# Moving the eighth mask of each batch from VectorE to GpSimd in a graph-attention and expert-layer kernel

## The chip, the cores and the metric

One core of a Trainium2 chip runs the whole program. The metric is the device time of one execution in microseconds (us), as the median of several runs. The engines are TensorE (PE, with PEld for its weight loads), VectorE (DVE), ScalarE (ACT), GpSimd (POOL) and SyncE (SP, which here only issues DMAs). Each engine runs its own list of instructions in order, and semaphores tie the lists together.

## The reference

The inputs are 4096 rows of 128 features and an adjacency matrix of 4096 x 4096 integers. What matters here is the attention over the neighbours and what follows it:

```python
x = x + _L0_gnn_ref(_layernorm(x), adj, ...)     # graph attention
    e = h @ a_att[:F_] + (h @ a_att[F_:]).T
    att = jnp.where(adj > 0, e, MASK_FILL)
    att = jax.nn.softmax(att, axis=1)
    h_prime = att @ h
    emb = jax.nn.elu(h_prime)                    # then hyperbolic maps, sigmoid
x = x + _L0_ffn_ref(_layernorm(x)[None], ...)[0] # top 2 of 8 experts, gelu
```

Since the softmax weight of an edge depends, up to a factor of the row, on the neighbour alone, `att @ h` becomes a product of a matrix of zeros and ones (`adj > 0`) with weighted rows `g`, divided by the same product with the weights. The comparison `adj > 0` of all 16.8 million integers is the mask that this study is about.

## The kernel before, in words

The 4096 rows are handled in 8 batches of 512 (`NB` = 8, `GB` = 4 blocks of 128). A batch needs 4 x 4096 columns of the adjacency matrix; they come as 8 pieces (`NP` = 8) of 128 x 2048 int32, 1 MB each. Piece n = 8b + q lands in one of six buffers, `raw[n % 6]`; SP issues the load of piece n only after the mask of piece n - 6 is made (`masked(sp, n - RAWS)`), in the order of n.

A mask is the piece turned into 0.0 and 1.0 in fp32r, in `mask[:, q, :]`, of which there are eight. DVE makes seven of the eight of a batch (`make_mask`, L979), ACT the fourth (`act_mask`, q = 3, two passes of 1.9 us). `mask[:, q]` may be written again when TensorE has finished the half of the batch before that reads it: the semaphore `s_at` counts halves, and q = 4 to 7 of batch b wait for `s_at` = 2b, the end of batch b - 1.

TensorE's `attend(b, h, ...)` (L558) does 32 matmuls of 128 x 512 for each half h: half 0 reads masks 0 to 3, half 1 masks 4 to 7. Between the parts of them stand the small products of earlier batches. In `batch(b)` with c = b - 1 these are: 8 matmuls of half 0, `rows_of_sums(c)` (L580, L581), `turn(c-3)` (L596), 16 of half 0, `gate(c-3)` (L602), the last 8 of half 0, the first 16 of half 1, `places(c-3)` (L610, L613), the last 16 of half 1.

Everything after the attention is elementwise work in a fixed order. DVE's list in `batch(b)`: masks 4, 5 with `norm_scale` between, `divide(c)` (L1189), mask 6, `exp_bound` (L1219), mask 7, `elu(c)` (L1196), `exp_root` (L1224 to L1228), `log_bounds(c)` (L1201 to L1203), `choice1` (L1270 to L1281), mask 0 of the next batch, `log_roots` (L949 to L1210), `choice2` (L1286 to L1290, whose last output is `both`), mask 1, `residual` (L1239), mask 2, `gate_weights`, `place` (to L1313, which writes `slot`), `variance` (to L1254). ACT's list in a batch: `evict` (L771, L772), `deviation`, `sigmoid` (L801 to L809, with two table loads), `elu_exp` (L787 to L791), `square_y` (L796), `normalise` (L815), `gate_exp`, `log_roots`, mask 3 (L840, L842).

GpSimd makes constants at the start and then has one job in this stage: for batch b it waits until `place(b)` on DVE has written `slot`, issues one small instruction (`pass_wait`, L470) and eight indirect DMAs (L485) that scatter the rows of the batch to the experts' regions. `place(b)` stands in the lists of batch b + 4, so GpSimd does nothing before batch 4. From about 275 us on the experts run over 72 tiles of rows, and the results are gathered and added.

Of the kernel before, what the change touches and what calls it, by code (L numbers as in the profile page):

```python
# [12 lines left out]
ALU = mybir.AluOpType  # L13
# [7 lines left out]
GB = 4  # L21
NB = NT // GB
# [24 lines left out]
NP = 2 * GB  # L47
QW = GB * P
RAWS = 6
PIECES = NB * NP  # L50
# [4 lines left out]
NGC = NT // GCH  # L55
UNIT_AT = NT - 1
AQ = 3

PARTS = 2
PART = F32R  # L60
# [24 lines left out]
def gnn_moe_kernel(nc, x_rows, xT_in, adjT, wg_in, wgT_in, wa_in, waT_in, a2_in, gate_in, bg_in, w1_in, b1_in, w2_in, b2_in, out):  # L85
# [4 lines left out]
    with ExitStack() as ctx:  # L90
# [3 lines left out]
        def sem(name):  # L94
            return ctx.enter_context(nc.semaphore(name))
# [13 lines left out]
        raw = at("raw", [P, RAWS, PW], I32, RAW)  # L109
        mask = at("mask", [P, NP, PW], PART, MASK)  # L110
# [102 lines left out]
        s_adj = [sem(f"adj_in{i}") for i in range(RAWS)]  # L213
# [42 lines left out]
        s_mask = sem("mask_ready")  # L256
        s_mka = sem("act_mask_ready")
        s_mks = sem("act_mask_first_pass")
        s_at = sem("halves_done")
        s_ev = sem("sums_evicted")  # L260
        s_po = sem("sums_turned")
# [57 lines left out]
        def masked(eng, n):  # L319

            b, q = n // NP, n % NP
            if b >= 1 and q == AQ:
                eng.wait_ge(s_mka, b)
            else:
                eng.wait_ge(s_mask, n + 1 - max(0, b - 1) - (b >= 1 and q > AQ))

        block = ctx.enter_context(nc.Block())

# [2 lines left out]
        def _(sp):  # L331
# [51 lines left out]
                    masked(sp, n - RAWS)  # L383
                    sp.dma_start(raw[:, n % RAWS, :], piece(n)).then_inc(s_adj[n % RAWS], 16)

            masked(sp, PIECES - 3)
            masked(sp, PIECES - NP + AQ)
            sp.dma_start(w1, w1_in).then_inc(s_w, 16)
            masked(sp, PIECES - 1)
            sp.dma_start(w2, w2_in).then_inc(s_w, 16)  # L390
# [43 lines left out]
        @block.gpsimd  # L434
        def _(pool):
            st = Steps(pool, s_pc)
            st.did(pool.memset(ident[:], 0.0))
            st.did(pool.memset(ones[:], 1.0))
            st.did(pool.memset(onesb[:], 1.0))
            st.did(pool.memset(nhalf[:], -HALF_LN_SCALE))  # L440
            st.did(pool.memset(hsum[:, D:G], float(N)))
            st.did(pool.memset(spare, 0.0))
            st.did(pool.iota(ia[:, 0:NT], pattern=[[1, NT]], base=0, channel_multiplier=NT))
            st.settle()
            pool.affine_select(out=ident[:], in_=ident[:], compare_op=ALU.not_equal, fill=1.0,
                               base=0, pattern=[[-1, P]], channel_multiplier=1).then_inc(s_const, 1)

            st.did(pool.affine_select(out=ltri[:], in_=onesb[:], compare_op=ALU.is_gt, fill=0.0,
                                      base=0, pattern=[[1, P]], channel_multiplier=-1))
            st.did(pool.tensor_copy(tokid[:], ia[:, 0:NT]))  # L450
            st.settle()
            st.step(pool.iota(ia[:, 0:SLOTS], pattern=[[1, SLOTS]], base=0, channel_multiplier=0))
            st.did(pool.tensor_copy(slotno[:], ia[:, 0:SLOTS]))
            st.did(pool.tensor_copy(iota8[:], ia[:, 0:E]))
            st.settle()
            st.step(pool.iota(ia[:, 0:E], pattern=[[REGION, E]], base=0, channel_multiplier=0))
            st.did(pool.tensor_copy(region0[:], ia[:, 0:E]))
            st.did(pool.tensor_copy(run[:], ia[:, 0:E]))
            st.settle()

            st.step(pool.iota(ia[:, 0:SPARE], pattern=[[P, SPARE]], base=TOP * N + E * P, channel_multiplier=1))
            st.step(pool.tensor_copy(spare[:, :, D + 1], ia[:, 0:SPARE]))
            st.step(pool.iota(ia[:, 0:E], pattern=[[P, E]], base=TOP * N, channel_multiplier=1))
            pool.tensor_copy(padid[:], ia[:, 0:E]).then_inc(s_const, 1)
            pool.wait_ge(s_const, 2)
            pool.dma_start(disp[E * REGION:, :].rearrange("(e p) r -> p e r", p=P), spare).then_inc(s_spare, 16)

            def pass_wait(i, done):

                pool.tensor_tensor(out=still[:, i:i + 1], in0=nhalf[:], in1=nhalf[:], op=ALU.add).then_inc(done, 1)  # L470

            def padding_rows():
                pool.wait_ge(s_at, 2 * NB)
                st.step(pool.memset(pad, 0.0))
                pool.tensor_copy(pad[:, :, D + 1], padid[:]).then_inc(s_padz, 1)

            for b in range(NB):
                if b == NB - 3:
                    padding_rows()
                pool.wait_ge(s_sl, b + 1)  # L480
                pass_wait(4 + b % XR, s_sp)
                for c in range(TOP):
                    for k in range(GB):
                        i = c * GB + k
                        pool.indirect_dma_start(disp, bass.IndirectOffsetOnAxis(slot[:, b % XR, i:i + 1], axis=0),  # L485
                                                xrow[:, b % XR, k, c, :], None).then_inc(s_sc[b % XR], 16)
            with pool.Fori(0, SLOTS // 4) as o:
                for j in range(4):
                    s = 4 * o + j
                    pool.wait_ge(s_ys, s + 1)  # L490
                    pool.wait_ge(s_yi, s + 1)
                    pass_wait(j, s_yp)
                    pool.indirect_dma_start(planes, bass.IndirectOffsetOnAxis(yid[:, j:j + 1], axis=0),  # L493
                                            ys[:, j, :], None).then_inc(s_yo[j], 16)
# [3 lines left out]
        def _(pe):  # L498
# [46 lines left out]
            def attend(b, h, par, first, last, wait_sums=False):  # L545

                edges = mask[:, GB * h:GB * (h + 1), :].rearrange("p k (a i) -> p a k i", a=HALF)
                if first == 0:
                    if h == 0:
                        pe.wait_ge(s_mka, b)  # L550
                        pe.wait_ge(s_mask, NP + (NP - 1) * (b - 1) + AQ)
                    else:
                        pe.wait_ge(s_mask, NP + (NP - 1) * b)
                    if wait_sums:
                        pe.wait_ge(s_ev, b - 1)
                for a in range(first, last):
                    for k in range(PARTS):
                        m = mmul(ps[par][:], g[:, k, HALF * h + a, :], edges[:, a],  # L558
                                 start=(h == 0 and a == 0 and k == 0), stop=(h == 1 and a == HALF - 1 and k == PARTS - 1))
                if last == HALF:  # L560
                    m.then_inc(s_at, 1)
# [142 lines left out]
        def _(act):  # L704
# [131 lines left out]
            def act_mask(b):  # L836
                n = NP * b + AQ
                act.wait_ge(s_adj[n % RAWS], 16 * (n // RAWS + 1))
# [104 lines left out]
        def _(v):  # L943
# [29 lines left out]
            def make_mask(b, q, first=False):  # L973

                n = NP * b + q
                v.wait_ge(s_adj[n % RAWS], 16 * (n // RAWS + 1))
                if not first:
                    v.wait_ge(s_at, 2 * b + (q // GB - 1))
                TS(mask[:, q, :], raw[:, n % RAWS, :], 0, None, ALU.is_gt).then_inc(s_mask, 1)  # L979
# [345 lines left out]
            def batch(b):  # L1325

                c = b - 1
                lst = log_steps(c)
                if c >= 1:
                    est = exp_steps(c - 1)  # L1330
                if c >= 3:
                    cst = choice_steps(c - 3)
                make_mask(b, 4)
                if c >= 2:
                    norm_scale(c - 2)
                make_mask(b, 5)
                divide(c)
                make_mask(b, 6)
                if c >= 1:
                    exp_bound(c - 1)  # L1340
                make_mask(b, 7)
                elu(c)
                if c >= 1:
                    exp_root(c - 1, est)
                log_bounds(c, lst)
                if c >= 3:
                    choice1(c - 3, cst)
                if b < NB - 1:
                    make_mask(b + 1, 0)
                log_roots(c, lst)  # L1350
                if c >= 3:
                    choice2(c - 3, cst)
                if b < NB - 1:
                    make_mask(b + 1, 1)
                if c >= 1:
                    residual(c - 1, est)
                    assert est.n == EC
                log_scale(c)
                if b < NB - 1:
                    make_mask(b + 1, 2)  # L1360
                if c >= 3:
                    gate_weights(c - 3, cst)
                    place(c - 3)
                if c >= 1:
                    variance(c - 1)
                assert lst.n == EB and (c < 3 or cst.n == CHO)
# [25 lines left out]
            l, m, n, o = NB - 1, NB - 2, NB - 3, NB - 4  # L1392
# [161 lines left out]
```

## Time and profile before

| what | value |
|---|---|
| time, median of 3 runs | 445.88 us (442.53 to 445.88) |
| time of the profiled execution | 448.36 us |
| its span in the trace | 446.5 us |
| mean granted TensorE clock | 0.859 |
| busy in the span | PE 76%, PEld 66%, DVE 65%, ACT 61%, POOL 38% |
| attention stage (first half of batch 0 to the end of batch 7) | 49.4 to 215.4 us |
| lengths of batches 1 to 7, from the end of one to the end of the next | 18.2, 19.5, 19.1, 23.9, 25.4, 23.8, 20.7 us |
| end of the routing, and experts | 215.4 to 275 us, and 275 to 446.5 us |

Busy shares are means over stages that have different limits; what one instruction is worth is read in its own stage, from the waits there. The end of a batch is taken here where ACT begins to evict its sums (L771). Granted clocks are shares of TensorE's full 2.4 GHz; 0.5 is its lower level of 1.2 GHz.

### The profile page before, as it was taken

The page shows a single profiled execution, that of the slowest core. Times are in us where ns is not written, and L with a number is a line of the kernel's source. Part 1 is how long each engine was busy: PE and PEld are TensorE (multiplying, and loading weights), DVE is VectorE, ACT ScalarE, POOL GpSimd, SP SyncE. Part 2 cuts the span into 40 slices and gives each one's busy share as a digit, 9 for nine tenths or more (in the row PEclk, how much of TensorE's full clock was granted, in tenths as well). Part 3 has the DMA queues.
Part 4 walks back from the last instruction along what each step waited for, and adds up shares of the span by engine and source line. Part 5 has one row for each costly group of instructions (what it writes and reads, how often), then busy time and mean ns, then how long its engine had stood idle before and what let it go on. Part 6 is the DMA issues. An engine that isn't in the chain of part 4 may idle for free.

```text
span 446.5 us, 9344 instructions
## 1 busy us (share of the span) xinstructions
PE 337.5 (76%) x2213; PEld 296.9 (66%) x2213; DVE 289.2 (65%) x1218; ACT 273.7 (61%) x891; POOL 169.7 (38%) x243
## 2 busy tenths in 40 slices
PE   0824999999899979898830230899999999999600
PEld 0722777787678857777620220899999999999600
DVE  0698955567768787695667866266666666666335
ACT  1362744878887876877645010587888878888500
POOL 4000000000000726254677365066666667666700
PEclk9985999989979988989755555699999999999955
DMA  4999979999999999958211012122222222222189
GB/s 90 382 421 421 408 305 426 421 421 422 421 421 382 369 392 382 371 179 366 84 54 42 24 51 84 46 73 74 61 74 69 71 66 76 67 69 66 43 268 302
DMA packets 34497, 97.82 MB, mean 219 GB/s; under 512 B 5922, under 2 KB 20512, under 8 KB 26016
## 3 DMA queue, kind: packets, MB, share of 16 engines
q1 hardware_dynamic: 29968, 87.94, 52.4%
q0 software_dynamic: 4496, 9.52, 6.0%
q8 instruction: 12, 0.20, 0.2%
q14 instruction: 21, 0.17, 0.1%
HBM read 85.29 MB, written 12.14 MB: 218 GB/s over the span
## 4 chain that ended last, share of the span: by engine, by line
PE 54%; DVE 15%; ACT 13%; DMA 5%; issue 5%; POOL 3%; SPq 3%; POOLq 0%; DVEq 0%
PE ps L665 15%; PE ps L674 14%; PE ps L558 12%; PE ps L570 3%; POOL disp L485 3%; DMA x<-in_x_rows 2%; DVE mask L979 2%; PE ps L525 2%; PE ps L656 2%; PE ps L581 2%; PE ps L580 2%; ACT te L804 1%; ACT sqj L796 1%; ACT L809 1%; ACT L801 1%
## 5 line engine op out<-in xcount | busy, mean ns | idle before, releaser
L558 PE MATMUL ps<-mask,g 128*128 128x512 f32 x448 | 115.5, 418 | 2.1 <-ACT mask L842 2.1
L558 PEld LDWEIGHTS ps<-mask,g 128*128 128x128 f32 x448 | 89.2, 203 | 22.1 <-ACT mask L842 2.5
L470 POOL TENSOR_TENSOR still<-nhalf 128x1 f32<-128x1 f32 x80 | 17.7, 222 | 221.8 <-DVE slot L1313 176.2
L901 ACT ACTIVATE hT<-ps,b1c 128x128 f32<-128x128 f32 x288 | 81.8, 374 | 2.9 <-PE ps L665 2.6
L665 PE MATMUL ps<-xsT,w1c 128*128 128x128 f32 x576 | 78.8, 282 | 0.0
L493 POOL DMA_INDIRECT planes<-ys,yid x72 | 74.2, 1031 | 12.1 <-issue 11.5
L485 POOL DMA_INDIRECT disp<-xrow,slot x64 | 71.3, 1115 | 18.3 <-issue 18.2
L674 PE MATMUL ps<-w2c,hT 128*128 128x128 f32 x576 | 75.8, 275 | 0.0
L979 DVE TENSOR_SCALAR mask<-raw 128x2048 fp32r<-128x2048 int32 x57 | 69.1, 1220 | 6.1 <-PE ps L558 3.7
L665 PEld LDWEIGHTS ps<-xsT,w1c 128*128 128x128 f32 x576 | 72.4, 197 | 0.2
L674 PEld LDWEIGHTS ps<-w2c,hT 128*128 128x128 f32 x576 | 70.0, 192 | 0.0
L1472 DVE TENSOR_SCALAR w1c<-w 128x512 f32 x72 | 31.2, 434 | 44.6 <-issue 33.5
L911 ACT ACTIVATE ys<-ya,xs 128x128 f32<-128x128 f32 x72 | 29.5, 409 | 24.3 <-DVE ya L1487 23.3
L1478 DVE TENSOR_SCALAR w2c<-w 128x512 f32 x72 | 31.7, 441 | 9.3 <-PE ps L674 8.8
L656 PE MATMUL ps<-ident,xs 128*128 128x128 f32 x72 | 20.3, 282 | 16.6 <-DMA xs<-disp 16.6
L917 ACT ACTIVATE xsT<-ps 128x128 f32<-128x128 f32 x72 | 21.8, 303 | 17.1 <-PE ps L656 17.1
L596 PE MATMUL ps<-ident,xrow 128*128 128x128 f32 x32 | 7.2, 363 | 21.7 <-DVE xrow L1371 21.7
L1487 DVE TENSOR_TENSOR ya<-ps,b2c 128x128 f32<-128x128 f32 x72 | 20.3, 282 | 3.5 <-PE ps L674 3.5
L715 ACT ACTIVATE bv<-bv 128x4 f32<-128x4 f32 (+1 forms) x40 | 7.9, 197 | 22.9 <-DVE bv L1209 11.7
L656 PEld LDWEIGHTS ps<-ident,xs 128*128 128x128 f32 x72 | 10.6, 147 | 17.0 <-issue 16.2
L596 PEld LDWEIGHTS ps<-ident,xrow 128*128 128x128 f32 x32 | 4.5, 176 | 22.4 <-DVE xrow L1371 21.9
L728 ACT ACTIVATE sqj<-ps 128x127 bf16<-128x127 f32 x32 | 8.3, 290 | 16.7 <-DVE vec L970 16.7
(223 smaller groups left out, 522.9 us busy)
## 6 DMA issues: line engine op xcount, KB each, us to landing
raw<-in_adjT SPq DMA_DIRECT2D x64, 1024.0 KB, 8.9
xs<-disp SPq DMA_DIRECT2D x72, 65.0 KB
w<-in_w SPq DMA_DIRECT2D x2, 2048.0 KB, 9.9
yplane<-planes SPq DMA_DIRECT2D x16, 256.0 KB, 6.0
x<-in_x_rows SPq DMA_DIRECT2D x4, 512.0 KB, 9.0
xT<-in_xT SPq DMA_DIRECT2D x4, 512.0 KB, 9.4
out<-x SPq DMA_DIRECT2D x8, 256.0 KB, 5.3
planes<-ys,yid POOLq DMA_INDIRECT x72
```

What stands on the lines that cost most here:

```text
L485: pool.indirect_dma_start(disp, bass.IndirectOffsetOnAxis(slot[:, b % XR, i:i + 1], axis=0), xrow[:, b % XR, k, c, :], None).then_inc(s_sc ...
L493: pool.indirect_dma_start(planes, bass.IndirectOffsetOnAxis(yid[:, j:j + 1], axis=0), ys[:, j, :], None).then_inc(s_yo[j], 16)
L558: m = mmul(ps[par][:], g[:, k, HALF * h + a, :], edges[:, a], start=(h == 0 and a == 0 and k == 0), stop=(h == 1 and a == HALF - 1 and k = ...
L656: pe.transpose(ps[(4, 7)[j % 2]][:, 0:P], xs[:, j, 0:D], ident[:]).then_inc(s_T, 1)
L665: m = mmul(ps[j % 4][:, k * P:(k + 1) * P], w1c[:, j % 4, k * P:(k + 1) * P], xsT[:, j % 4, :], start=True, stop=True)
L674: m = mmul(ps[5 + j % 2][:, 0:D], hT[:, j % 4, k * P:(k + 1) * P], w2c[:, j % 4, k * P:(k + 1) * P], start=(k == 0), stop=(k == HK - 1))
L901: m = act.activation(hT[:, j % 4, k * P:(k + 1) * P], ps[j % 4][:, k * P:(k + 1) * P], ACT.Gelu, bias=b1c[:, j % 4, k:k + 1])
L911: act.activation(ys[:, j % 4, :], ya[:, j % 2, :], ACT.Copy, scale=xs[:, j, D:D + 1]).then_inc(s_ys, 1)
L917: act.activation(xsT[:, j % 4, :], ps[(4, 7)[j % 2]][:, 0:P], ACT.Copy).then_inc(s_Tc, 1)
L979: TS(mask[:, q, :], raw[:, n % RAWS, :], 0, None, ALU.is_gt).then_inc(s_mask, 1)
L1472: TS(w1c[:, j % 4, :], w1[:, bass.ds(e * H, H)], 1.0, None, ALU.mult)
L1478: TS(w2c[:, j % 4, :], w2[:, bass.ds(e * H, H)], 1.0, None, ALU.mult)
```

## The change

GpSimd makes mask 7 (`PQ` = 7) of batches 1 to 7 with the same comparison, DVE makes six a batch, and batch 0 stays as it was. A new semaphore `s_mkp` counts GpSimd's masks. TensorE waits for it ahead of half 1, and SP ahead of the load into the buffer that mask 7 has read. In GpSimd's list the masks of batches 1 to 4 stand ahead of the first scatter, and that of batch b + 4 right after the scatter of batch b - 1 and ahead of that of batch b. The load of the experts' weights `w1` waits for mask 6 of the last batch instead of 5 and 3; that of `w2` waits for mask 7 as before, now GpSimd's.

```diff
--- before.py
+++ after.py
@@ -55,6 +55,7 @@
 NGC = NT // GCH
 UNIT_AT = NT - 1
 AQ = 3
+PQ = 7
 
 PARTS = 2
 PART = F32R
@@ -256,6 +257,7 @@
         s_mask = sem("mask_ready")
         s_mka = sem("act_mask_ready")
         s_mks = sem("act_mask_first_pass")
+        s_mkp = sem("pool_mask_ready")
         s_at = sem("halves_done")
         s_ev = sem("sums_evicted")
         s_po = sem("sums_turned")
@@ -321,8 +323,10 @@
             b, q = n // NP, n % NP
             if b >= 1 and q == AQ:
                 eng.wait_ge(s_mka, b)
+            elif b >= 1 and q == PQ:
+                eng.wait_ge(s_mkp, b)
             else:
-                eng.wait_ge(s_mask, n + 1 - max(0, b - 1) - (b >= 1 and q > AQ))
+                eng.wait_ge(s_mask, n + 1 - 2 * max(0, b - 1) - (b >= 1 and q > AQ))
 
         block = ctx.enter_context(nc.Block())
 
@@ -383,8 +387,7 @@
                     masked(sp, n - RAWS)
                     sp.dma_start(raw[:, n % RAWS, :], piece(n)).then_inc(s_adj[n % RAWS], 16)
 
-            masked(sp, PIECES - 3)
-            masked(sp, PIECES - NP + AQ)
+            masked(sp, PIECES - 2)
             sp.dma_start(w1, w1_in).then_inc(s_w, 16)
             masked(sp, PIECES - 1)
             sp.dma_start(w2, w2_in).then_inc(s_w, 16)
@@ -474,9 +477,19 @@
                 st.step(pool.memset(pad, 0.0))
                 pool.tensor_copy(pad[:, :, D + 1], padid[:]).then_inc(s_padz, 1)
 
+            def pool_mask(b):
+                n = NP * b + PQ
+                pool.wait_ge(s_adj[n % RAWS], 16 * (n // RAWS + 1))
+                pool.wait_ge(s_at, 2 * b)
+                pool.tensor_scalar(mask[:, PQ, :], raw[:, n % RAWS, :], 0, None, ALU.is_gt).then_inc(s_mkp, 1)
+
+            for b in range(1, GB):
+                pool_mask(b)
             for b in range(NB):
                 if b == NB - 3:
                     padding_rows()
+                if b + GB < NB:
+                    pool_mask(b + GB)
                 pool.wait_ge(s_sl, b + 1)
                 pass_wait(4 + b % XR, s_sp)
                 for c in range(TOP):
@@ -548,9 +561,10 @@
                 if first == 0:
                     if h == 0:
                         pe.wait_ge(s_mka, b)
-                        pe.wait_ge(s_mask, NP + (NP - 1) * (b - 1) + AQ)
+                        pe.wait_ge(s_mask, NP + (NP - 2) * (b - 1) + AQ)
                     else:
-                        pe.wait_ge(s_mask, NP + (NP - 1) * b)
+                        pe.wait_ge(s_mkp, b)
+                        pe.wait_ge(s_mask, NP + (NP - 2) * b)
                     if wait_sums:
                         pe.wait_ge(s_ev, b - 1)
                 for a in range(first, last):
@@ -1338,7 +1352,6 @@
                 make_mask(b, 6)
                 if c >= 1:
                     exp_bound(c - 1)
-                make_mask(b, 7)
                 elu(c)
                 if c >= 1:
                     exp_root(c - 1, est)
```

The list of GpSimd, before. The rows are what follows the constants: `still` is the small instruction of `pass_wait`, `disp` the scatter with its eight DMAs, of batches 0 to 2 here.

```order
L470 TENSOR_TENSOR still<-nhalf 128x1 [waits rows_addressed]
L485 DMA disp<-xrow,slot 34816x130 x8
L470 TENSOR_TENSOR still<-nhalf 128x1 [waits rows_addressed]
L485 DMA disp<-xrow,slot 34816x130 x8
L470 TENSOR_TENSOR still<-nhalf 128x1 [waits rows_addressed]
L485 DMA disp<-xrow,slot 34816x130 x8
```

The same place now, from the mask of batch 3 to that of batch 6 (`adj_in` is the landing of the raw piece, `halves_done` is `s_at`, `rows_addressed` the end of `place`):

```order
L484 TENSOR_SCALAR mask<-raw 128x2048 [waits halves_done,adj_in1]
L484 TENSOR_SCALAR mask<-raw 128x2048 [waits halves_done,adj_in3]
L473 TENSOR_TENSOR still<-nhalf 128x1 [waits rows_addressed]
L498 DMA disp<-xrow,slot 34816x130 x8
L484 TENSOR_SCALAR mask<-raw 128x2048 [waits halves_done,adj_in5]
L473 TENSOR_TENSOR still<-nhalf 128x1 [waits rows_addressed]
L498 DMA disp<-xrow,slot 34816x130 x8
L484 TENSOR_SCALAR mask<-raw 128x2048 [waits halves_done,adj_in1]
```

The masks of batches 5, 6 and 7 are each queued behind the eight DMAs of a scatter; those of batches 1 to 4 have nothing ahead of them.

The list of DVE in batch 5, from `divide` to `log_bounds`, before:

```order
L1189 RECIPROCAL bv<-ps 128x2 [waits elu_exp,sums_turned]
L979 TENSOR_SCALAR mask<-raw 128x2048 [waits halves_done,adj_in0]
L1219 TENSOR_SCALAR bv<-bv 128x4 [waits sigmoid_squared]
L979 TENSOR_SCALAR mask<-raw 128x2048 [waits halves_done,adj_in1]
L1196 SCALAR_TENSOR_TENSOR ty<-te,ta 128x512 [waits elu_exp]
L1224 RECIPROCAL bt<-bv 128x4 [waits exp_vectors_from_act,exp_vectors_for_act]
```

And now, where all line numbers of DVE are higher by 14:

```order
L1203 RECIPROCAL bv<-ps 128x2 [waits elu_exp,sums_turned]
L993 TENSOR_SCALAR mask<-raw 128x2048 [waits halves_done,adj_in0]
L1233 TENSOR_SCALAR bv<-bv 128x4 [waits sigmoid_squared]
L1210 SCALAR_TENSOR_TENSOR ty<-te,ta 128x512 [waits elu_exp]
L1238 RECIPROCAL bt<-bv 128x4 [waits exp_vectors_from_act,exp_vectors_for_act]
```

Mask 7 is gone between `exp_bound` and `elu`; nothing else of DVE's order moved.

## Rows read from the trace of the kernel before

**Rows 1.** Waits from 60 to 216 us: total, times, longest.

```profile
DVE ty L1196 <- ACT ta L791: 16.5, 7, 3.5
```

**Rows 2.** Chain that ended last, batch 5: start, us, what.

```profile
159.08 0.17 DVE bv L1201
...
163.54 0.20 DVE both L1290
...
164.32 6.60 PE ps L558 x16
...
170.95 0.68 ACT alone L771
```

**Rows 3.** DVE in order of time, 143 to 215 us; idle before in brackets.

```profile
152.26 1.23 DVE L979 TENSOR_SCALAR mask<-raw 128x2048 fp32r<-128x2048 int32 x1
156.97 0.69 DVE L1196 SCALAR_TENSOR_TENSOR ty<-te,ta 128x512 f32<-128x512 f32 x1 [3.48 <-ACT ta L791]
...
159.35 0.40 DVE L1203 TENSOR_SCALAR bv<-bv 128x4 f32<-128x4 f32 x1
...
183.35 0.17 DVE L1201 TENSOR_SCALAR bv<-bv 128x4 f32<-128x4 f32 x1 [0.72 <-ACT sqj L796]
...
183.62 0.17 DVE L1203 TENSOR_SCALAR bv<-bv 128x4 f32<-128x4 f32 x1
...
206.23 0.17 DVE L1201 TENSOR_SCALAR bv<-bv 128x4 f32<-128x4 f32 x1 [0.72 <-ACT sqj L796]
```

**Rows 4.** DVE in order of time, batch 1: the step after mask 7.

```profile
73.33 0.69 DVE L1196 SCALAR_TENSOR_TENSOR ty<-te,ta 128x512 f32<-128x512 f32 x1 [0.80 <-ACT ta L791]
```

**Rows 5.** POOL in order of time, scatters of batches 0 to 2.

```profile
149.90 2.28 POOL L485 DMA_INDIRECT disp<-xrow,slot  x1 [0.30 <-issue]
152.48 1.85 POOL L485 DMA_INDIRECT disp<-xrow,slot  x1 [0.30 <-issue]
...
158.81 0.97 POOL L485 DMA_INDIRECT disp<-xrow,slot  x1 [0.31 <-issue]
169.41 0.19 POOL L470 TENSOR_TENSOR still<-nhalf 128x1 f32<-128x1 f32 x1 [9.63 <-DVE slot L1313]
...
180.89 0.97 POOL L485 DMA_INDIRECT disp<-xrow,slot  x1 [0.30 <-issue]
193.52 0.19 POOL L470 TENSOR_TENSOR still<-nhalf 128x1 f32<-128x1 f32 x1 [11.65 <-DVE slot L1313]
...
205.96 0.97 POOL L485 DMA_INDIRECT disp<-xrow,slot  x1 [0.30 <-issue]
```

**Rows 6.** PE in order of time, 120 to 216 us.

```profile
122.37 3.65 PE L558 MATMUL ps<-mask,g 128*128 128x512 f32 x8 [2.08 <-ACT mask L842]
...
155.37 5.73 PE L558 MATMUL ps<-mask,g 128*128 128x512 f32 x24
163.79 0.19 PE L610 MATMUL ps<-both,ltri 128*128 128x8 bf16 x1 [2.69 <-DVE both L1290]
...
203.79 5.73 PE L558 MATMUL ps<-mask,g 128*128 128x512 f32 x24
210.66 0.18 PE L610 MATMUL ps<-both,ltri 128*128 128x8 bf16 x1 [1.14 <-DVE both L1290]
```

**Rows 7.** Stretches of PE: from:to, us, busy (count), granted clock, DMA share, GB/s.

```profile
163.80:170.40 6.60, 6.60 (x29) 0.51 1.00 361
...
210.70:215.40 4.70, 4.70 (x37) 1.00 0.03 10
```

**Rows 8.** POOL's groups by line: xcount, busy us, mean ns, idle before.

```profile
L453 POOL CAST slotno<-ia 128x72 f32<-128x72 int32 x1 | 0.2, 243 | 0.1
...
L454 POOL CAST iota<-ia 128x8 f32<-128x8 int32 x1 | 0.2, 190 | 0.0
```

**Rows 9.** ACT in order of time, start of batch 7: `deviation`.

```profile
194.86 0.21 ACT L715 ACTIVATE bv<-bv 128x4 f32<-128x4 f32 x1 [1.52 <-DVE bv L1254]
```

**Rows 10.** The loads into `raw`, from issue to landing.

```profile
DMA to landing us min/median/max: 5.1/8.6/11.6
```

## The prediction

> **What bounds the kernel now.** The change touches only the attention stage, so I read first the chain of work that ended last, there. In batch 5 it passes from ACT to DVE's `elu`, back to ACT, to `log_bounds` on DVE, along DVE to `both`, through PE's small products and the last 16 matmuls, and back to ACT's eviction [rows 2]. No mask 7 lies on it, in any batch. The list of waits says why: ahead of `elu`, the step that follows mask 7 on DVE, DVE was idle in all seven batches, 16.5 us in sum and up to 3.5 [rows 1]; the reader should see that each of these waits is for ACT's last step before `elu`. The shortest is that of batch 1, 0.80 us [rows 4]. So this stage is a loop of ACT and DVE, with PE at its end: PE itself waits for `both` in the middle of half 1, 2.69 us in batch 5 and 1.14 in batch 7 [rows 6].
>
> **What goes from DVE: worth nothing.** Seven masks of 1.23 us [rows 3] leave DVE, 8.6 us of its busy time. All of it lay in front of a wait for ACT, so `elu` starts when it did and DVE waits 1.23 us longer. Term: 0 us.
>
> **What GpSimd's mask takes.** No row shows GpSimd comparing 2048 elements. From below the nearest is its cast from int32 to f32: 190 ns for 8 elements a partition, 243 for 72 [rows 8], so 0.83 ns an element, and 1.9 us for 2048. From above I let the conversion and the comparison each cost such a pass: 0.19 + 2 x 1.70 = 3.6 us. A comparison of converted integers is more than a cast, and whether the two overlap in its loop nothing here shows; I take the middle, 2.7 us.
>
> The Trainium skill (GPSIMD Engine Reference, Engine selection) calls one-input work on GpSimd roughly line-rate. By that page's clock of 1.2 GHz and one element per cycle, an estimate is 1.7 us; the sum below would then be near its lower end.
>
> **Batches 1 to 4: hidden.** GpSimd has nothing queued ahead of these masks. It can start at the end of the batch before, like DVE's mask 4, or when its piece lands. What it can harm there is DVE: if an instruction of DVE has to wait until GpSimd's is over (shown for the other direction below), mask 6 slips by at most 2.7 us, and the cover is DVE's idle before `elu` plus the 1.23 us set free: 2.0 us in batch 1 [rows 4]. In batches 2 to 4 DVE's idle there was 1.85 us or more, so the cover is 3.1. Cost 0; if the cover is gone, at most 0.7 us in batch 1, and about 0.5 in each of the others at 3.6 us a mask.
>
> **Batches 5 to 7: the mask stands behind a scatter.** GpSimd runs its list in order. The last DMA of the scatter of batch 0 starts at 158.81 and takes 0.97, so the scatter ends at 159.8 [rows 5]. One of its DMAs takes 1.85 us under mask 7 on DVE instead of 0.97; without that mask it ends about 158.9. The mask of batch 5, which DVE made at 152.26 [rows 3], is now made from 158.9 to about 161.7. The scatters of batches 1 and 2 (169.41 to 181.9, and 193.52 to 206.9 [rows 5]) likewise end 5 us and 3 us after PE and DVE could have used the mask. Two things follow.
>
> *PE waits.* In batch 5, PE's 24 matmuls from 155.37 are 8 of half 0 and then 16 of half 1 [rows 6]; at 0.24 us each, half 1 began at 157.3. Now it begins at 161.7. PE was idle 2.69 us behind them for `both` [rows 6], so part of the 4.4 us is covered. But PE's clock matters: after the idle of 2.69 us it had 0.51 of its clock, the level of 1.2 GHz, and the 16 matmuls took 6.6 us [rows 2, 7]; after 1.14 us it had 1.00 [rows 6, 7]; after 2.08 us, 8 matmuls took 3.65 [rows 6], the slow rate again. After 4.4 us I expect the slow level: half 1's first 16 end at 161.7 + 6.6 = 168.3, and with the small products (0.4) and 16 at full speed (3.5) PE ends at 172.2, where it ended at 170.95 [rows 2]. PE's share in batch 5 is +1.3 us.
>
> *DVE waits.* That GpSimd and DVE hold each other up is in the rows: scatter DMAs take 2.28 and 1.85 us while DVE runs its 1.23 us masks, and 0.97 otherwise [rows 5, 3]. In the other direction there is one small sign: `log_bounds`' last step took 0.40 us beside the scatter DMA of 158.81, and 0.17 in the next batch [rows 3, 5]. If GpSimd's mask holds DVE for its whole length, then in batch 5 `log_bounds`, due at 159.08 and on the chain [rows 2], starts at 161.7: +2.6 us for DVE, its `variance` and the next `deviation` of ACT. Of this 1.4 us reaches the next batch, since ACT was waiting for PE there until 170.95 anyway.
>
> The Trainium skill (SBUF — State Buffer, SBUF: two separate sides) states this as a rule against the change: the two engines share a pair of ports, held exclusively for the whole instruction by whichever comes first, and the other fully blocks. The trace agrees for DMAs of GpSimd behind DVE's masks (2.28 against 0.97 us); a long instruction of GpSimd ahead of DVE no run here shows yet. By the rule the sum is the 7 us below, without it the second rival.
>
> The same working for batch 6, moved by 1.4 us: `place` is 2.6 us late, the scatter ends at 183.8, the mask runs to 186.6, and `log_bounds`, due at 183.35 [rows 3] + 1.4 = 184.75, waits 1.85 us. What the next batch waits for there is DVE, not PE: ACT stood idle for `variance` until 194.86 [rows 9]. So +1.85, in all 3.25. Batch 7, moved by 3.25: the scatter ends at 209.4, the mask at 212.1, and `log_bounds`, due at 206.23 [rows 3] + 3.25, is held 2.6 us (3.25 + 2.6 = 5.85). PE's half 1 began at 203.79 + 8 x 0.24 = 205.7 [rows 6], now at 212.1 instead of 208.95, with 3.2 us of idle, so at the slow level; its first 16 end at 218.7, and with small products (0.5, and 0.4 for the turned rows) and the last 16 (3.6) PE ends at 223 instead of 215.4. That is +7.5, or +5.9 with the full clock, where DVE decides. What follows, the routing of the last batches, hangs on that end without slack, as the chain goes through ACT's eviction and PE's rows.
>
> **What else moves.** Per batch, SP's load of piece 8b + 13 waits for GpSimd: in batches 5 and 6 some 8 us later than before. Issued at 161.7 in batch 5, it is wanted by DVE after mask 4 of the next batch, which can't start before 170.95 [rows 2], so 10 us later at the least; a load lands in 8.6 us at the median and 5.1 where none is queued [rows 10]. Nothing. The weights `w2` are loaded 10 us later, 60 us before they are used. That a scatter is shorter without mask 7 beside it (0.9 us in batch 5) is counted above.
>
> **The sum.** 0 (DVE) + 0 (batches 1 to 4) + 1.4 + 1.85 + 3.75 = 7.0 us; the last lies between DVE's 2.6 and PE's 4.25, nearer to PE's, since the slow level followed both of the longer idles seen. Against the profiled execution: span 446.5 to 453.5, time 448.36 to 455.4. The median of the runs shown is 445.88, 2.5 us below the profiled one, so the forecast is 445.88 + 7.0 = 452.9 us. With a mask of 1.9 us the same steps give 0.5 + 1.05 and then +3.3 to 5.3 in all; with 3.6 us they give 2.3 + 2.75 + 5.6 = 10.6, and with the 0.5 us of each of the early batches some 12: 449 to 458.
>
> **Rivals.** *Faster: DVE sets the pace.* If ACT itself waited for DVE's early part (`divide`, the step that lets ACT start `elu_exp`), fewer masks there would pull the whole loop forward, by up to 7 x 1.23 = 8.6 us, to 437.3. It decides once DVE's idle before `elu` is zero; it was 0.80 to 3.5 us in seven of seven [rows 1, 4], and in batches 5 to 7 GpSimd's lateness would remain. 0.05.
>
> *No change: the new wait takes the place of an old one.* GpSimd doesn't hold up DVE for more than a moment (0.23 us in the 0.40 row [rows 3]), and PE keeps its clock, so that PE's waits for `both` (2.69 and 1.14 us [rows 6]) swallow most of the lateness. Then batch 5 gives 4.4 - 2.7 less the 3.1 us that its slow 16 matmuls cost before, about 0; batch 7, 212.1 - 208.95 - 1.14 = 2.0. Total 2, 447.9 us. Against it stands the slow clock after each longer idle seen. 0.23.
>
> *Slower still.* GpSimd's comparison costs about as much as four casts' slope, or is held up by DVE's masks in turn: 5 us or more a mask. Then the cover of batches 1 to 4 (2.0 to 3.1 us) is gone, about 2 us each, and the late three cost 4 to 5 each: 445.88 + 8 + 13 = 467. It decides from 3.1 us a mask. 0.10.
>
> The Trainium skill (GPSIMD Engine Reference, Elementwise — side-by-side cycle accounting) gives 4497 ns for a two-input addition of 2048 elements, 1.96 times DVE's. An estimate by that would lie near this rival; the comparison has one input.
>
> **How the numbers follow.** The forecast, with its own range of 449 to 458, has 0.62; the rivals 0.05, 0.23 and 0.10. The range takes in the no-change case with the scatter of the runs, 446, and goes a little over the top of the forecast, 459; outside lie the faster case and the slowest. A measurement of this kernel can tell about 1% from no change, 4.5 us. The forecast reaches below that only with short masks, 0.04 of its 0.62; so slower 0.58 + 0.10 and a part of the no-change case whose clock falls once (3 us more), 0.02, make 0.70; same 0.25; faster 0.05.
>
> **What would show it.** In the changed trace: GpSimd's mask at 1.9 to 3.6 us; masks of batches 1 to 4 done well before half 1, those of 5 to 7 starting right behind a scatter; PE idle ahead of half 1 in batches 5 and 7 with GpSimd's mask as the releaser, and a granted clock near 0.5 behind it; DVE's `log_bounds` starting as GpSimd's mask ends; DVE's idle before `elu` longer by 1.2 us in batches 2 and 3. The prediction is wrong if GpSimd's mask takes over 4 us, if DVE runs on beside it, or if batches 1 to 4 become longer.

## The result and the profile after

The changed kernel takes 462.57 us in the median of 4 runs (461.89 to 462.99), the kernel before 445.03 (442.53 to 445.88): a ratio of 1.0379, 95% interval 1.0339 to 1.0420. The forecast was 452.9 us with a range up to 459. The direction was right, and the loss was 17.5 us instead of 7.0. Here and below the medians are of all runs, while the ratios leave out single executions of a kernel that took over 1.5% longer than its fastest.

The first thing to read is GpSimd in order of time (start, us, engine, line, operation, shapes, and in brackets the idle time ahead and what ended it):

```profile
67.10 6.35 POOL L484 TENSOR_SCALAR mask<-raw 128x2048 fp32r<-128x2048 int32 x1 [60.17 <-DMA raw<-in_adjT]
88.81 6.16 POOL L484 TENSOR_SCALAR mask<-raw 128x2048 fp32r<-128x2048 int32 x1 [15.36 <-DMA raw<-in_adjT]
108.63 5.37 POOL L484 TENSOR_SCALAR mask<-raw 128x2048 fp32r<-128x2048 int32 x1 [13.67 <-DMA raw<-in_adjT]
129.32 5.37 POOL L484 TENSOR_SCALAR mask<-raw 128x2048 fp32r<-128x2048 int32 x1 [15.32 <-DMA raw<-in_adjT]
...
159.30 0.98 POOL L498 DMA_INDIRECT disp<-xrow,slot  x1 [0.31 <-issue]
160.31 5.39 POOL L484 TENSOR_SCALAR mask<-raw 128x2048 fp32r<-128x2048 int32 x1
...
188.47 5.39 POOL L484 TENSOR_SCALAR mask<-raw 128x2048 fp32r<-128x2048 int32 x1
...
216.23 5.39 POOL L484 TENSOR_SCALAR mask<-raw 128x2048 fp32r<-128x2048 int32 x1
```

One mask takes 5.4 us (the first two, 6.35 and 6.16), twice the 2.7 that I took and well over the upper bound of 3.6. The places are as forecast: four masks start as their piece lands, and those of batches 5 to 7 directly behind a scatter.

What it does to DVE is plain in DVE's own rows, of batches 3 to 5:

```profile
109.01 6.07 DVE L993 TENSOR_SCALAR mask<-raw 128x2048 fp32r<-128x2048 int32 x1
115.00 0.15 DVE L1233 TENSOR_SCALAR bv<-bv 128x4 f32<-128x4 f32 x1
115.06 0.68 DVE L1210 SCALAR_TENSOR_TENSOR ty<-te,ta 128x512 f32<-128x512 f32 x1
...
130.22 0.24 DVE L1203 RECIPROCAL bv<-ps 128x2 f32<-128x2 f32 x2 [0.79 <-PE ps L595]
130.38 5.39 DVE L993 TENSOR_SCALAR mask<-raw 128x2048 fp32r<-128x2048 int32 x1
...
159.57 0.16 DVE L1239 SCALAR_TENSOR_TENSOR bt<-bv,bt 128x4 f32<-128x4 f32 x1
159.77 4.23 DVE L1240 SCALAR_TENSOR_TENSOR bv<-bv,bt 128x4 f32<-128x4 f32 x1
164.03 0.18 DVE L1242 RECIPROCAL bv<-bv 128x4 f32<-128x4 f32 x1
164.25 1.49 DVE L1215 TENSOR_SCALAR bv<-bv 128x4 f32<-128x4 f32 x1
```

A mask of 1.23 us on DVE [rows 3] lasts 6.07 or 5.39, and a step on 4 elements, 0.16 us otherwise, lasts 4.23: each began while GpSimd's mask ran (108.63 to 114.00, 129.32 to 134.69, 160.31 to 165.70) or as it was about to. Where GpSimd's mask began ahead of DVE's, DVE's ended 1.1 us after GpSimd's (115.08 against 114.00), just its own length. The two steps of `divide` at 130.22 take 0.24 us together inside such a mask: they are reciprocals that read PSUM. The reciprocal at 164.03, which reads no PSUM, also passes, in 0.18. So the hold is there, though not for every instruction of DVE. The Trainium skill's rule of the shared ports (SBUF — State Buffer, SBUF: two separate sides), which names two-port modes and two SBUF inputs, is borne out now in the direction that was open, with 6.07 against 1.23 us.

And TensorE in order of time, where [rows 6] had the 24 matmuls in one piece:

```profile
124.96 2.09 PE L572 MATMUL ps<-mask,g 128*128 128x512 f32 x8 [2.22 <-ACT mask L856]
...
156.81 2.09 PE L572 MATMUL ps<-mask,g 128*128 128x512 f32 x8
165.76 6.69 PE L572 MATMUL ps<-mask,g 128*128 128x512 f32 x16 [6.86 <-POOL mask L484]
172.28 0.18 PE L624 MATMUL ps<-both,ltri 128*128 128x8 bf16 x1
...
193.91 6.30 PE L572 MATMUL ps<-mask,g 128*128 128x512 f32 x16 [3.80 <-POOL mask L484]
...
221.68 5.54 PE L572 MATMUL ps<-mask,g 128*128 128x512 f32 x16 [3.78 <-POOL mask L484]
```

with the granted clock (the number ahead of the DMA share) in the stretches behind these waits:

```profile
165.80:172.40 6.60, 6.60 (x20) 0.55 0.84 305
...
193.90:200.10 6.20, 6.19 (x18) 0.59 0.84 293
...
221.70:227.10 5.40, 5.40 (x17) 0.68 0.79 288
```

Half 1 waits for GpSimd's mask in all three late batches, 14.4 us in sum. Of the 16 matmuls behind each wait most run at the lower level of 1.2 GHz in batches 5 and 6, and about half in batch 7. A wait alone does not settle that: behind the 2.22 us at 124.96 eight matmuls took 2.09 us, the full rate, where the kernel before had 3.65 behind 2.08 us [rows 6]. No wait for `both` is left in front of the small products: the new wait covers it.

The stage is best compared by where ACT begins to evict a batch (L771 before, L785 after). From the end of batch 0 to that of batch 4 it took 80.7 us before (64.83 to 145.54) and 81.4 after (65.30 to 146.72); from there to the end of batch 7 69.85 before (to 215.39) and 85.05 after (to 231.77). Of these 15.2 us batches 5, 6 and 7 have 4.5, 6.5 and 4.2: they last 29.9, 27.8 and 27.4 us, and before 25.4, 21.2 and 23.2. (The 23.8 and 20.7 given above for batches 6 and 7 before are misread; their sum is right.) Behind the stage the two executions take about the same, 231.1 and 229.4 us. Single executions of the same code differ by 2 us in these stretches, so only the 15 us are clear of that.

### The profile page after: what moved, and what is told of

Same layout as the page of the kernel before. It is cut to its first block, busy times and chain, and to the rows that moved or that the text cites. A ratio compares the mean times of both kernels' runs of the same rounds, so it can differ in the third digit from the quotient of the medians.

```text
span 461.2 us, 9350 instructions
## 1 busy us (share of the span) xinstructions
PE 340.7 (74%) x2213; PEld 297.0 (64%) x2213; DVE 312.3 (68%) x1211; ACT 274.2 (59%) x891; POOL 207.7 (45%) x250
## 4 chain that ended last, share of the span: by engine, by line
PE 49%; DVE 14%; POOL 11%; issue 8%; DMA 7%; ACT 6%; SPq 4%; POOLq 0%; DVEq 0%
PE ps L679 15%; PE ps L688 14%; PE ps L572 8%; POOL disp L498 7%; POOL mask L484 4%; DVE mask L993 3%; PE ps L584 3%; DMA x<-in_x_rows 2%; PE ps L538 2%; PE ps L670 2%; DMA raw<-in_adjT 2%; DMA yplane<-planes 2%; PE ps L595 1%; PE ps L594 1%; SPq L429 1%
## 5 line engine op out<-in xcount | busy, mean ns | idle before, releaser
L572 PE MATMUL ps<-mask,g 128*128 128x512 f32 x448 | 119.5, 425 | 19.4 <-POOL mask L484 15.4
L572 PEld LDWEIGHTS ps<-mask,g 128*128 128x128 f32 x448 | 90.4, 206 | 42.4 <-POOL mask L484 17.2
L484 POOL TENSOR_SCALAR mask<-raw 128x2048 fp32r<-128x2048 int32 x7 | 39.4, 5631 | 104.6 <-DMA raw<-in_adjT 104.5
L498 POOL DMA_INDIRECT disp<-xrow,slot x64 | 69.4, 1084 | 18.3 <-issue 18.3
L993 DVE TENSOR_SCALAR mask<-raw 128x2048 fp32r<-128x2048 int32 x50 | 72.4, 1455 | 5.2 <-PE ps L584 3.0
```

The lines of the kernel that those rows point to most:

```text
L484: pool.tensor_scalar(mask[:, PQ, :], raw[:, n % RAWS, :], 0, None, ALU.is_gt).then_inc(s_mkp, 1)
```

## The experiments

The theories are: A, the mask's lateness behind the scatter is paid, through TensorE and DVE in parallel, each enough for most of it; B, the holding of DVE is paid, wherever it is; C, TensorE's wait and its clock are paid. "Batches 1 to 4" and "5 to 7" below are the two stretches just given, one execution each.

**Which batches pay.** GpSimd makes the masks of batches 1 to 4 alone (`LAST` is `GB`):

```diff
-                if b + GB < NB:
-                    pool_mask(b + GB)
+                if b == 0:
+                    pool_mask(GB)
...
                     exp_bound(c - 1)
+                if b > LAST:
+                    make_mask(b, PQ)
```

> GpSimd makes the eighth mask of batches 1 to 4 alone, which have no scatter ahead of them; DVE makes it in batches 5 to 7. Theory A (the lateness behind a scatter is what is paid, and where there is none the 5.4 us mask is covered): 445 to 447 us, as the changed trace shows batches 1 to 4 together only 0.7 us longer. Rival B (a long GpSimd instruction costs wherever it holds DVE up): four sevenths of the 17.5 us, about 455.

450.5 us against 446.76: 1.0100 (1.0064 to 1.0136). Neither number fits: some 4.5 us, 1.1 a batch in the mean, more than A's nothing and less than B's ten. The sum of the change thus splits into 1.0% here and, by subtraction, 2.8% in batches 5 to 7. What was held is in DVE's rows, and the third row is ACT's:

```profile
70.05 3.87 DVE L998 TENSOR_SCALAR mask<-raw 128x2048 fp32r<-128x2048 int32 x1
73.84 0.67 DVE L1215 SCALAR_TENSOR_TENSOR ty<-te,ta 128x512 f32<-128x512 f32 x1
...
89.05 5.33 DVE L1238 TENSOR_SCALAR bv<-bv 128x4 f32<-128x4 f32 x1
92.56 1.82 DVE L1215 SCALAR_TENSOR_TENSOR ty<-te,ta 128x512 f32<-128x512 f32 x1
94.41 0.20 ACT L734 ACTIVATE bv<-bv 128x4 f32<-128x4 f32 x1 [2.24 <-DVE bv L1238]
```

`elu` (L1215 here) now follows the held step without idle, where [rows 4] had 0.80 us in front of it: the cover of 2.0 to 3.1 us is used up by a mask of 5.4. What is over is paid in part only, since 3.4 us in batch 1 and 2.3 in each of the others would be 10. There is also a way that the prediction does not have: ACT itself waits for the held `exp_bound` (L1238), 2.24 us in batch 2. In this trace and in the changed kernel's, batches 1 and 2 keep their lengths (18.1 and 19.6 us), and batch 3 is the longer one, by over 2 us.

**Ahead of the scatter or behind it.** All seven masks on GpSimd, each ahead of the scatter that it stood behind:

```diff
-            for b in range(1, GB):
+            for b in range(1, GB + 1):
...
-                if b + GB < NB:
-                    pool_mask(b + GB)
+                if b + GB + 1 < NB:
+                    pool_mask(b + GB + 1)
```

> All seven masks on GpSimd, but those of batches 5 to 7 stand ahead of the scatter instead of behind it. Theory A: the masks start at the end of the batch before and are done some 10 us earlier, before half 1 begins and before DVE's elu, so 445 to 449 us. Rival B: DVE is held for the same 5.4 us a batch, now in its masks 4 to 6, so 455 to 463.

452.18 us: 1.0128 (1.0053 to 1.0203). Most of the loss is gone, by the place in GpSimd's list alone, with the same seven instructions. It ends between the two expectations, and next to the experiment before: what batches 5 to 7 add to the 1.0% of the early ones, some 0.3%, lies within the intervals. B, by which the hold costs the same anywhere, falls.

**TensorE's wait alone.** DVE makes all masks again, and TensorE still waits for GpSimd, which runs 19 tiny instructions in the mask's place (`SMALL` is 18):

```diff
-                pool.tensor_scalar(mask[:, PQ, :], raw[:, n % RAWS, :], 0, None, ALU.is_gt).then_inc(s_mkp, 1)
+                for i in range(SMALL):
+                    st.step(pool.tensor_tensor(out=still[:, 0:1], in0=nhalf[:], in1=nhalf[:], op=ALU.add))
+                pool.tensor_tensor(out=still[:, 0:1], in0=nhalf[:], in1=nhalf[:], op=ALU.add).then_inc(s_mkp, 1)
```

> DVE makes all its masks again, and TensorE still waits for GpSimd ahead of half 1; in the place of its mask GpSimd runs 19 tiny instructions (128 x 1) that together should last about 5.4 us and hold nobody up for long. Theory C (TensorE's wait and the lower clock behind it pay): 456 to 460 us. Rival B (DVE being held pays): 446 to 449. Theory A takes the two as parallel results of one lateness, each enough for most of it: 454 to 459.

462.78 us, 1.0372 (1.0312 to 1.0432): the whole loss, without any long instruction on GpSimd, and with DVE's masks at their 1.2 us. One blemish: the tiny instructions took 5.5 to 8.4 us from the first to the last (most of them 0.19, single ones up to 1.34), so that TensorE waited longer in batch 5 than in the changed kernel:

```profile
170.08 6.22 PE L575 MATMUL ps<-mask,g 128*128 128x512 f32 x16 [11.17 <-POOL still L487]
176.51 5.75 PE L575 MATMUL ps<-mask,g 128*128 128x512 f32 x24
```

Batches 5 to 7 took 85.15 us, as in the changed kernel (85.05), but batch 5 has 3.7 us more of it and the other two less. In batch 6 most of the difference is the clock: there 16 matmuls behind a wait of 3.37 us took 3.94 us, where the changed kernel needed 6.30 behind 3.80.

**The holding of DVE alone.** DVE makes all masks, TensorE waits for DVE alone, and in batches 5 to 7 GpSimd runs the same comparison behind the scatter, in place on the raw piece that nobody reads any more (the load into that buffer waits for it, as in the changed kernel):

```diff
+            def pool_pass(b):
+                n = NP * b + PQ
+                pool.wait_ge(s_mask, NP * (b + 1) - b)
+                pool.tensor_scalar(rawf[:, n % RAWS, :], raw[:, n % RAWS, :], 0, None, ALU.is_gt).then_inc(s_mkp, 1)
...
+                if b >= 1 and b + GB < NB:
+                    pool_pass(b + GB)
```

> DVE makes all its masks and TensorE waits for DVE alone; GpSimd runs the same comparison of 128 x 2048 in batches 5 to 7, behind the scatter as in the changed kernel, on the raw piece in its own place, which nobody reads. Rival B (DVE being held pays): 457 to 462 us. Rival C (only TensorE's wait pays): 445 to 448. Theory A: 453 to 458.

465.42 us: 1.0441 (1.0366 to 1.0517). Also the whole loss, and more. DVE and TensorE in batch 5, in one row each:

```profile
158.53 6.10 DVE L1214 TENSOR_SCALAR bv<-bv 128x4 f32<-128x4 f32 x1
```

```profile
168.93 0.19 PE L622 MATMUL ps<-both,ltri 128*128 128x8 bf16 x1 [7.27 <-DVE both L1302]
```

A step of `log_bounds` (due at 159.08 in [rows 2]) lasts 6.10 us, and 10 us later TensorE waits 7.27 us for `both`, where it waited 2.69 [rows 6]. So each of the two is enough by itself for most of the loss, and the changed kernel, which has both, does not pay them twice: A in its main part. Both runs lie above every range expected for them, by 2.8 and 3.4 us (A's by 3.8 and 7.4). The hold alone even costs 4.4% in batches 5 to 7, against 2.8 there for both together. What of this is the longer wait of the first run and DVE's six masks against seven in the second is open.

**The size of the term.** A plain conversion in the place of the comparison, which gives the same zeros and ones for this adjacency:

```diff
-                pool.tensor_scalar(mask[:, PQ, :], raw[:, n % RAWS, :], 0, None, ALU.is_gt).then_inc(s_mkp, 1)
+                pool.tensor_copy(mask[:, PQ, :], raw[:, n % RAWS, :]).then_inc(s_mkp, 1)
```

> The changed kernel with a plain conversion from int32 to fp32r on GpSimd in the place of the comparison; the adjacency holds only zeros and ones, so the mask comes out the same, but for other integers it would not. If the prediction failed by the length of the instruction alone: GpSimd's cast extrapolates to 1.9 us from the short casts, and the steps of the prediction then give 3.3 to 5.3 us over before, so 449 to 452. Rival: the conversion of int32 is what is slow in GpSimd's loop, the cast takes 4 us or more as well, and the time stays at 457 to 463.

451.38 us: 1.0090 (1.0061 to 1.0119), by that ratio 4.0 us over before (3.6 between the medians), inside the 3.3 to 5.3 that the prediction's steps give for 1.9 us. And the cast is what [rows 8] extrapolate to:

```profile
107.12 1.90 POOL L484 CAST mask<-raw 128x2048 fp32r<-128x2048 int32 x1 [18.50 <-DMA raw<-in_adjT]
...
156.99 1.91 POOL L484 CAST mask<-raw 128x2048 fp32r<-128x2048 int32 x1
```

**Shorter holds, no less lateness.** Each comparison cut in eight (`CUTS` is 8):

```diff
-                pool.tensor_scalar(mask[:, PQ, :], raw[:, n % RAWS, :], 0, None, ALU.is_gt).then_inc(s_mkp, 1)
+                for i in range(CUTS):
+                    cut = slice(PW // CUTS * i, PW // CUTS * (i + 1))
+                    m = pool.tensor_scalar(mask[:, PQ, cut], raw[:, n % RAWS, cut], 0, None, ALU.is_gt)
+                m.then_inc(s_mkp, 1)
```

> The changed kernel with each of GpSimd's masks cut into eight comparisons of 256 columns, some 0.7 us each, so that DVE can be held for 0.7 us at a time and the whole mask takes 5.5 to 7 us. If TensorE's wait alone is enough for most of the loss: 458 to 465 us. If the holding of DVE is the larger part: 450 to 456.

463.77 us: 1.0364 (1.0331 to 1.0397). The eight pieces, where DVE gets in between, take longer together, as this group of eight shows,

```profile
157.67 8.56 POOL L487 TENSOR_SCALAR mask<-raw 128x256 fp32r<-128x256 int32 x8
```

while DVE's small steps in that stretch are held for 0.3 to 0.5 us each instead of 4.23:

```profile
158.23 0.50 DVE L1219 TENSOR_SCALAR bv<-bv 128x4 f32<-128x4 f32 x1 [0.55 <-ACT sqj L814]
158.63 0.47 DVE L1220 TENSOR_SCALAR bv<-bv 128x4 f32<-128x4 f32 x1
159.13 0.42 DVE L1221 TENSOR_SCALAR bv<-bv 128x4 f32<-128x4 f32 x1
```

What DVE is spared, TensorE waits longer. From 60 to 235 us its waits are these, 15.4 us in the changed kernel and 22.0 here:

```profile
PE ps L572 <- POOL mask L484: 15.4, 4, 6.9
```

```profile
PE ps L576 <- POOL mask L487: 22.0, 4, 10.0
```

The loss stays.

**What GpSimd's instruction costs.** A different operation in each batch, in the changed kernel's places (one execution, no comparison of times):

```diff
+                if b == 1:
+                    m = pool.tensor_copy(dst, src)
+                elif b == 2:
+                    m = pool.tensor_scalar(dst, src, 1.0, None, ALU.mult)
+                elif b == 3:
+                    m = pool.tensor_scalar(dst, srcf, 0, None, ALU.is_gt)
...
+                else:
+                    m = pool.tensor_scalar(dst, src, 0, 0.0, ALU.is_gt, ALU.add)
```

> One look at what GpSimd's instruction takes, with another operation in each batch: 1 conversion int32 to fp32r; 2 multiplication by one; 3 the comparison with its input read as f32; 4 minimum with one; 5 a copy read as f32; 6 the comparison in two halves; 7 the comparison with an addition of zero. Batches 3 and 5 leave the mask's values out of the reference's. If the conversion of the input is the cost: 1, 2 and 4 about 5.4 us, 3 and 5 about 2. If the comparison is: 3, 6 and 7 about 5.4 (6 in two of 2.7), 1 and 5 about 1.9, 2 and 4 between.

```profile
67.64 1.97 POOL L487 CAST mask<-raw 128x2048 fp32r<-128x2048 int32 x1 [60.69 <-DMA raw<-in_adjT]
87.54 5.40 POOL L489 TENSOR_SCALAR mask<-raw 128x2048 fp32r<-128x2048 int32 x1 [17.93 <-DMA raw<-in_adjT]
107.97 5.38 POOL L491 TENSOR_SCALAR mask<-raw 128x2048 fp32r<-128x2048 f32 x1 [15.04 <-DMA raw<-in_adjT]
128.53 5.49 POOL L493 TENSOR_SCALAR mask<-raw 128x2048 fp32r<-128x2048 int32 x1 [15.17 <-DMA raw<-in_adjT]
...
159.63 1.90 POOL L495 CAST mask<-raw 128x2048 fp32r<-128x2048 f32 x1
...
184.54 2.81 POOL L497 TENSOR_SCALAR mask<-raw 128x1024 fp32r<-128x1024 int32 x1
187.30 2.78 POOL L498 TENSOR_SCALAR mask<-raw 128x1024 fp32r<-128x1024 int32 x1
...
211.70 7.12 POOL L500 TENSOR_SCALAR mask<-raw 128x2048 fp32r<-128x2048 int32 x1
```

It is neither the conversion (input as f32: 5.38) nor the comparison (a multiplication: 5.40, a minimum: 5.49). Each of the three operations with a scalar took 2.6 to 2.7 ns an element on GpSimd, and a conversion or copy 0.9 to 1.0. Both theories of the expectation fall. With a second operation in the same instruction it was 7.12; how much of that is DVE's work beside it is open.

**A short mask in the right place.** The conversion, ahead of the scatter (the two edits above together):

> Conversion in the place of the comparison, and the masks of batches 5 to 7 ahead of the scatter. If a short mask (1.9 us) at the right place is covered by DVE's idle before elu: 444 to 448 us, no change against before, and no gain, since DVE's own masks were covered already. If GpSimd costs wherever it runs: 449 to 453. If DVE's relief is worth something once GpSimd is quick: under 442.

445.70 us: 0.9962 (0.9922 to 1.0001). Once more, in five rounds:

> The same kernel as in the run before with conversion and masks ahead of the scatter, in more rounds, since its interval of 0.992 to 1.000 left open whether it is a gain. If DVE's relief is worth nothing: ratio 0.997 to 1.003. If it is a small gain: 0.992 to 0.997.

445.82 us: 0.9974 (0.9937 to 1.0010). GpSimd makes one mask in eight without a loss that shows, and that DVE has 8.6 us less to do brings at most 0.6% here. DVE still waits ahead of `elu` in all seven batches, as in [rows 1]:

```profile
DVE ty L1210 <- ACT ta L805: 18.2, 7, 3.8
```

**What bounds the stage.** The kernel before, with DVE's `choice2` moved ahead:

```diff
                     choice1(c - 3, cst)
+                    choice2(c - 3, cst)
                 if b < NB - 1:
                     make_mask(b + 1, 0)
                 log_roots(c, lst)
-                if c >= 3:
-                    choice2(c - 3, cst)
```

> The kernel before, all masks as they were, with DVE's choice2, whose output TensorE waits for in the middle of half 1, moved ahead of mask 0 of the next batch and of log_roots. A test of what bounds the stage: if it is the chain through choice1 and choice2 to TensorE's last 16 matmuls, the waits of 2.69, 1.40 and 1.14 us go, with the low clock behind the first: 440 to 444 us. If the loop of ACT and DVE is as long without it: 445 to 447, no change.

444.37 us: 0.9967 (0.9934 to 1.0000). TensorE's wait for `both` shrinks, in the list of waits from 60 to 216 us, before and here:

```profile
PE ps L610 <- DVE both L1290: 5.2, 3, 2.7
```

```profile
PE ps L610 <- DVE both L1290: 1.2, 2, 1.0
```

But the time hardly moves, and the interval reaches no change. That the loop of ACT and DVE is about as long without this wait would explain it; it is not shown. Both edits together:

> Both: conversion on GpSimd ahead of the scatter, and choice2 moved forward. If the two are independent, the product of their ratios; if GpSimd's mask is worth something only where DVE has become the bound, better than that: 438 to 442 us.

443.88 us: 0.9909 (0.9872 to 0.9946). Between the medians, 443.88 and 446.46, it is 0.994, and so is the product of the two single ratios: that they help each other is not shown. It has the lowest median of the study, 2.6 us below the kernel before. The conversion in it is good only for an adjacency of zeros and ones.

## Why the prediction was wrong, step by step

**What fails: the length of GpSimd's mask.** The step that went wrong is "From above I let the conversion and the comparison each cost such a pass: 0.19 + 2 x 1.70 = 3.6 us", and the 2.7 us taken from it. The lower end was exact (cast: 1.90 us), but the upper was built from the wrong unit: the trace before has no comparison with a scalar on GpSimd, and two casts are no bound for one. It measures 5.4 us. With that size the prediction's own steps give 4.0, 4.5 and 6.5 us for batches 5, 6 and 7, 15 in all, and they grew by 4.5, 6.5 and 4.2, 15.2 in all, in the profile. The sum agrees better than the split, and with 2 us between single executions that is in part luck.

**Batches 1 to 4 hidden: wrong for the real length.** The cover of 2.0 to 3.1 us was read rightly; 5.4 us goes over it, and the first experiment measures 1.0%, 4.5 us. The same steps would give up to 10 us for a mask of 5.4 us, so the cover is not the hard edge that they take it for, and ACT's wait for `exp_bound` is not in them. With a mask of 1.9 us ahead of every scatter no cost shows (0.9974); whether one of 2.7 would be hidden no run shows.

**DVE's relief worth nothing: right, as far as can be told.** In the runs that make the mask harmless, 0.9974 (0.9937 to 1.0010).

**Batches 5 to 7 behind a scatter: right.** Where the masks would start (158.9 forecast, 160.31 in a batch that began 1.2 us later), what would wait for them, and that TensorE would fall to the lower clock. The clock is the loosest of these: the 3.94 us for 16 matmuls in the third experiment show that a wait of over 3 us does not always bring the lower level. Put ahead of the scatter, the same masks cost 1.3% instead of 3.8. With the conversion, the sum for 1.9 us came out at 4.0 us of 3.3 to 5.3.

**DVE held for the whole instruction: right in the main,** with the exception of reciprocals, from PSUM and from elsewhere. The step of 4.23 us at 159.77 also ended 1.7 us ahead of GpSimd's mask, and the one at 164.25 was then held to its end (165.74 against 165.70); why the first came through earlier is open. That the two waits are parallel was in the sum (the later of the two decides), and the third and fourth experiments show it in the main.

**The rivals.** "Slower still", at 0.10, had the true price a mask and gave 467 us; it overstated the early batches (2 us each; about 1.1 in the mean measured). "No change" asked that DVE not be held and TensorE keep its clock; neither held. "Faster" asked that DVE set the pace; DVE's idle before `elu` said no, and the conversion ahead of the scatter bears it out. Two of the prediction's three signs of being wrong came: a mask over 4 us, and longer early batches.

The page of the Trainium skill that calls one-input work on GpSimd roughly line-rate (GPSIMD Engine Reference, Engine selection) fits the cast (1.90 us against the estimate of 1.7) and not the operations with a scalar (5.4). The 4497 ns that it has for a two-input addition would have been the nearer guide.

## What to carry to other kernels

An instruction given to an engine that is idle by its share of the span must be placed in that engine's list: ask what stands ahead of it there when it is wanted, and who waits behind it. Where the trace has no row of the operation on that engine and size, the upper bound must not be built from a cheaper operation, and a short measurement of the instruction is worth more than the rest of the sum. Before freeing an engine, read what ends the idle time behind the freed step: where that was another engine in all cases, the relief was worth 0.6% at most here, and could not pay for the waits that the move added.

## What the runs showed of the hardware

On GpSimd a copy or conversion of 128 x 2048 elements took 1.90 to 1.97 us, and a comparison, a multiplication or a minimum with a scalar 5.4 to 5.5 us, the comparison with either type of input. DVE's steps were held by it for up to 6.10 us, even those on four elements a partition, while reciprocals passed, two from PSUM in 0.24 us and one from elsewhere in 0.18. Cut in eight, GpSimd's mask held DVE's small steps for 0.5 us at a time, but took 8.56 us instead of 5.39 beside a busy DVE. TensorE's 16 matmuls behind a wait of 3.4 to 3.8 us took 3.94 us in one trace and 6.30 in another.
